# The velocity factors of the token sums in a ring of their own, and a weight chunk's high part made behind the first step of its group

## The edit

The velocity factors get a ring vel, placed behind h_sb, which ScalarE fills from steps with one copy per step, each issued behind the high parts of the step after. VectorE's sums read it. GpSimd's next factors wait for the transposes of three steps earlier instead of for the token sums of three steps earlier. In ScalarE's loop over groups the chunk's high part moves from behind the high parts of the group's third step to behind those of its first.

```diff
--- before.py
+++ after.py
@@ -149,6 +149,7 @@
 
         c1_lo = at_lo[:, 1:3].rearrange("p r k b -> p (r k b)")
         h_sb = sb("h_sb", [P, RING, D], F32, s1)
+        vel = sb("vel", [P, RING, C], F32, s1)
         chunk = sb("chunk", [P, CH], F32, s1)
 
         x_sb = chunk[:, 0:(T + 1) * (C - 1)].rearrange("p (t c) -> p t c", t=T + 1)
@@ -264,6 +265,7 @@
         s_yc = sem("s_yc")
         s_fin = sem("s_fin")
         s_tail = sem("s_tail")
+        s_vel = sem("s_vel")
         s_cb = sem("s_cb")
         s_xr = sem("s_xr")
         s_h2st = sem("s_h2st")
@@ -485,7 +487,7 @@
                 s = slot[:, j, :]
                 if isinstance(t, int) and t in (0, FIRST):
                     pool.wait_ge(s_pre, N_PRE // 2 if t < FIRST else N_PRE)
-                after(pool, s_acc, (t - RING + 1) * C if not isinstance(t, int) or t >= RING else 0)
+                after(pool, s_ta, t - RING + 1 if not isinstance(t, int) or t >= RING else 0)
                 nc.gpsimd.tensor_copy(s[:, O_V:SLOT], steps[:, t, K_V:PK]).then_inc(s_slot, 1)
                 nc.gpsimd.tensor_copy(
                     s[:, O_C1:O_C1 + 3 * C1_STEP].rearrange("p (r c) -> p r c", c=C1_STEP)[:, :, 0:C1],
@@ -611,6 +613,13 @@
                 nc.scalar.activation(at_xy[:, j, :, :], t5_ps[:, 0:2 * NB].rearrange("p (k b) -> p k b", k=2),
                                      ACT.Copy).then_inc(s_athi, 1)
 
+            def velocity(j, t):
+                if isinstance(t, int) and t in (0, FIRST):
+                    act.wait_ge(s_pre, N_PRE // 2 if t < FIRST else N_PRE)
+
+                after(act, s_acc, (t - RING + 1) * C if not isinstance(t, int) or t >= RING else 0)
+                nc.scalar.activation(vel[:, j, :], steps[:, t, K_V:K_V + C], ACT.Copy).then_inc(s_vel, 1)
+
             def split_chunk(i):
                 act.wait_ge(s_chunk, (i + 1) * 16)
                 nc.scalar.activation(w_hi[:, bass.ds(i * CH, CH)], chunk[:], ACT.Copy).then_inc(s_chi, 1)
@@ -622,17 +631,22 @@
                 split_tile(k)
             for t in range(1, 3):
                 high_parts(t % RING, t)
+                velocity(t - 1, t - 1)
             act.wait_ge(s_rawlo, N_LO[3])
             split_chunk(0)
             with act.Fori(0, CHUNKS - 1) as n:
                 i = n + 1
                 for j in range(RING):
                     high_parts(j, i * RING + j)
-                split_chunk(i)
+                    velocity((j - 1) % RING, i * RING + j - 1)
+                    if j == 0:
+                        split_chunk(i)
             with act.Fori(0, T // RING - CHUNKS) as n:
                 i = n + CHUNKS
                 for j in range(RING):
                     high_parts(j, i * RING + j)
+                    velocity((j - 1) % RING, i * RING + j - 1)
+            velocity((T - 1) % RING, T - 1)
 
 
             act.wait_ge(s_qk, 1)
@@ -839,6 +853,7 @@
             def tokens(i, j, t, u):
 
                 after(dve, s_hst[j], 16 * i)
+                dve.wait_ge(s_vel, t + 1)
                 for l in range(C):
                     if l % (C // HALVES) == 0:
                         dve.wait_ge(s_u, HALVES * t + l // (C // HALVES) + 1)
@@ -847,7 +862,7 @@
                     o = l % (C // HALVES) * D
                     nc.vector.scalar_tensor_tensor(
                         h_sb[:, j, :], u_ps[:, u, l // (C // HALVES), o:o + D],
-                        slot[:, j, O_V + l:O_V + l + 1], prev, ALU.mult, ALU.add).then_inc(s_acc, 1)
+                        vel[:, j, l:l + 1], prev, ALU.mult, ALU.add).then_inc(s_acc, 1)
 
             factor(0, 0)
             split_tile(0)
```

## The program it belongs to

```python
def step(levels, v):
    e = [v]
    for k in range(1, d):
        e.append(_outer(e[-1], v) / (k + 1))
    ...
_, sigs = jax.lax.scan(step, init, dx)     # dx: 63 steps, C = 8 channels
h = transpose(sigs) @ W.T + b
h = h + attention(layernorm(h))
h = h + feed_forward(layernorm(h))         # 64 experts, top 6, and a shared one
```

## Baseline

| | |
|---|---|
| median of 3 executions | 1688.9 us (1687.14 to 1689.51) |
| the profiled execution's own time | 1688.9 us |
| its span | 1687.1 us |
| PE (TensorE matmul) busy | 1657.5 us, 98% |
| DVE (VectorE) busy | 1295.0 us, 77% |
| POOL (GpSimd) busy | 993.2 us, 59% |
| ACT (ScalarE) busy | 835.3 us, 50% |
| granted TensorE clock, mean | 0.998 |

### Its profile

How to read it: one execution, slowest core, us unless ns; L and a number is a source line. 1 busy time by engine, 2 the same in 40 slices (tenths; PEclk the granted TensorE clock), 3 DMA queues, 4 the chain that set the end, 5 groups by cost and what they waited for, 6 DMA issues and landing times.

```text
span 1687.1 us, 30860 instructions
## 1 busy us (share of the span) xinstructions
PE 1657.5 (98%) x7927; PEld 1368.6 (81%) x7927; DVE 1295.0 (77%) x3012; ACT 835.3 (50%) x1462; POOL 993.2 (59%) x1127
## 2 busy tenths in 40 slices
PE   5999999999999999999999999999999999999998
PEld 4888888888879888888888888888888888888886
DVE  7888888888857777777777777777778777777765
ACT  2111111111126666666666566666656666666664
POOL 5666666665515655665665655566566556556565
PEclk9999999999999999999999999999999999999999
DMA  3111010000014646554655655565565565556463
GB/s 99 28 29 29 29 29 29 29 19 9 16 36 114 133 116 137 134 123 121 137 127 126 132 121 121 130 143 119 122 132 123 128 139 124 122 130 136 113 137 81
DMA packets 183230, 164.70 MB, mean 98 GB/s; under 512 B 90564, under 2 KB 118972, under 8 KB 183200
## 3 DMA queue, kind: packets, MB, share of 16 engines
q1 hardware_dynamic: 183200, 164.35, 42.7%
HBM read 149.82 MB, written 14.45 MB: 97 GB/s over the span
## 4 chain that ended last, share of the span: by engine, by line
PE 89%; DMA 4%; issue 2%; DVE 2%; POOL 2%; SPq 1%; ACT 0%; POOLq 0%; DVEq 0%
PE u_ps L1078 7%; PE u_ps L1080 7%; PE u_ps L1079 7%; PE x_ps L1224 7%; PE x_ps L1230 6%; PE x_ps L1234 6%; PE x_ps L1225 6%; PE y_ps L1263 6%; PE y_ps L1266 6%; PE x_ps L1238 6%; PE x_ps L1231 6%; PE y_ps L1264 6%; DMA cbb<-routing_weights 4%; PE u_ps L1100 3%; PE ta_ps L1087 2%
## 5 line engine op out<-in xcount | busy, mean ns | idle before, releaser
L563 POOL TENSOR_TENSOR scaled<-sig,cbb 128x512 f32<-128x512 f32 (+1 forms) x512 | 650.9, 1275 | 471.8 <-ACT sig L704 390.5
L1015 DVE TENSOR_TENSOR x_ps<-x_ps,scaled 128x512 f32<-128x512 f32 (+1 forms) x512 | 352.0, 687 | 243.2 <-POOL scaled L563 241.2
L710 ACT ACTIVATE hid_hi<-x_ps 128x512 fp32r<-128x512 f32 (+1 forms) x544 | 322.5, 593 | 231.7 <-DVE x_ps L1015 213.7
L704 ACT ACTIVATE sig<-x_ps 128x512 f32<-128x512 f32 (+1 forms) x544 | 321.4, 591 | 171.8 <-PE x_ps L1234 115.1
L1021 DVE TENSOR_TENSOR hid_lo<-x_ps,hid_hi 128x512 fp32r<-128x512 f32 (+1 forms) x544 | 365.3, 671 | 25.9 <-ACT hid_hi L710 25.3
L1224 PE MATMUL x_ps<-x_hi,w_hi 128*128 128x512 f32 (+1 forms) x544 | 224.7, 413 | 0.3 <-ACT sig L704 0.3
L609 ACT ACTIVATE at_hi<-ta_ps 128x512 fp32r<-128x512 f32 x63 | 37.8, 599 | 377.0 <-PE t_ps L1089 377.0
L1230 PE MATMUL x_ps<-x_hi,w_hi 128*128 128x512 f32 (+1 forms) x544 | 210.7, 387 | 0.5 <-DVE hid_lo L1021 0.4
L1266 PE MATMUL y_ps<-hid_lo,w_hi 128*128 128x512 f32 (+1 forms) x544 | 210.3, 387 | 0.7 <-DVE hid_lo L1021 0.7
L1234 PE MATMUL x_ps<-x_lo,w_hi 128*128 128x512 f32 (+1 forms) x544 | 210.4, 387 | 0.0
L1225 PE MATMUL x_ps<-x_hi,w_lo 128*128 128x512 f32 (+1 forms) x544 | 210.3, 386 | 0.0
(11 more groups left out here) (150 smaller groups left out, 2406.9 us busy)
## 6 DMA issues: line engine op xcount, KB each, us to landing
cbb<-routing_weights SPq DMA_DIRECT2D x240, 512.0 KB, 6.1
chunk<-ffw SPq DMA_DIRECT2D x16, 408.0 KB, 3.1
cbb<-routing_weights SPq DMA_DIRECT2D x14, 384.0 KB, 5.0
h_tokens<-h_sb SPq DMA_DIRECT2D x63, 64.0 KB, 1.5
h_attended<-h SPq DMA_DIRECT2D x32, 126.0 KB
h2c<-h_attended SPq DMA_DIRECT2D x60, 64.0 KB, 2.3
out<-y_sb SPq DMA_DIRECT2D x60, 64.0 KB, 3.7
h_tok<-h_tokens SPq DMA_DIRECT2D x30, 126.0 KB
```

Of the source, the lines that this page charges most:

```text
L563: nc.gpsimd.tensor_tensor(scaled[:, j, 0:w], sig[:, j, 0:w], cbb[:, k % 2, (q - 2) % BATCH, 0:w], ALU.mult).then_inc(s_sc, 1)
L704: nc.scalar.activation(sig[:, SIG_SLOT[q], 0:width(g)], x1_ps[:, q % 2, 0:width(g)], ACT.Silu).then_inc(s_silu, 1)
L710: nc.scalar.activation(hid_hi[:, k, 0:width(g)], x3_ps[:, X3_SLOT[q], 0:width(g)], ACT.Copy).then_inc(s_hi, 1)
L1015: nc.vector.tensor_tensor(hid, hid, factor, ALU.mult).then_inc(s_h, 1)
```

## Measured

Change in run time: +4.7%.

| | before | after |
|---|---|---|
| median | 1689.13 us (6 runs) | 1768.76 us (6 runs, 1766.9 to 1770.81) |
| ratio to before | | 1.0474, interval 1.0464 to 1.0485 |
| the profiled execution's own time | 1688.9 us | 1770.63 us |
| its span | 1687.1 us | 1768.7 us |
| PE busy | 1657.5 us, 98% | 1684.2 us, 95% |

The kernel became 4.7% slower, by 79.6 us. The feed-forward stage is what it was: behind the last store of the token stage (issued at 472.93 us before, at 554.55 us now) both profiled executions run for 1214.2 us more. The loss lies in the token stage, and there in the 15 groups of three steps in whose course a chunk is loaded. The timelines of the changed kernel, 300 to 330 us, first the sync engine's and ScalarE's, then VectorE's and TensorE's.

A forecast was written before the change was run, and what follows sets the result against it. TensorE was taken to set the token stage's pace, one step per 7.03 us; 15 stands of 4.4 us make 66 us, about 64 after VectorE's absorption, on 1689 us. Forecast 1754 us, range 1738 to 1782, chance of slower 0.94.

The forecast's parts named there:

- The mechanism of the wait: Token stage: in-order ScalarE waits for the chunk's load until 308.4 us, delaying second high parts, VectorE's a_sb and TensorE's transposes.
- The ring's 63 copies cost nothing: ScalarE, token stage: the 63 small copies filling the new ring cost nothing by themselves, fitting in its idle time.
- GpSimd's earlier start gains nearly nothing: Token stage: GpSimd running ahead of the token sums helps only engines TensorE does not wait for; nearly no gain.
- over 6 us of idle time on ScalarE before each high part: Token stage: ScalarE's idle time before each high part, over 6 us, given as why the ring's copies are free.
- TensorE stands about 4.4 us per group, 15 times, 66 us: Token stage transposes: a_sb ready near 313.7 us, wanted at 309.25; 4.4 us never recovered, 15 chunks, 66 us.
- The 0.2 us per group that VectorE was to absorb: Token stage: VectorE absorbs part of the delay in waits it had anyhow, perhaps 0.2 us each.
- The subtraction: Token-stage total: 66 us, less perhaps 0.2 us each absorbed by VectorE, was put at about 64 us.
- The way to end not slower: Steady loop: VectorE and ScalarE run far enough ahead to hide late high parts; 1689 us; within 0.2% had chance 0.04.
- TensorE's clock could drop in such gaps; then up to 1785 us: Token stage: should TensorE's clock drop in the gaps, the time could come to 1785 us; no separate chance given.

## Review

### Why the prediction came out as it did

The forecast was 1754 us, 1738 to 1782; 1768.8 us were measured, 79.6 us more than before where 65 had been forecast. The mechanism of the wait was the one forecast. Two sizes were off, and they partly cancelled: the wait was taken too long, and what TensorE's clock loses behind it was left out of the sum.

**The main cause.** ScalarE works in order. The change put the copy that makes a loaded chunk's high part ahead of the high parts of the group's second step, which VectorE and then TensorE need. The load is issued only when the group before has been stored. In one group of the changed kernel it was issued at 315.11 us of the trace and the copy started at 318.25, while the high parts that stand behind the copy had had their input since 313.4. They ran at 319.04. TensorE, which had no slack, stood 3.73 us, until VectorE had finished a_sb, the input of its next transposes; then it ran at half its clock for some 3 us. Over the 15 groups that makes 5.4 us each. With the high part alone put back behind the third step the kernel took 1689.35 us (before: 1688.1), with the move made alone in the old kernel 1776.2, and with the copy left in its new place but the load issued two steps earlier 1684.38. The three together show that the move makes the whole loss, and that it does so only through the load. The Trainium skill, in "PSUM — Partial Sum Buffer", section "Engine vs sequencer instructions", says of ScalarE's, VectorE's and GpSimd's queues that they are strict FIFO. The trace agrees: the high part with its input ready did not pass the copy that waited 10.83 us.

**Point by point.**

- *The ring's 63 copies cost nothing, and GpSimd's earlier start gains nearly nothing.* Right: with both kept and the high part put back the ratio was 1.0007 (0.9997 to 1.0017). The reason given, over 6 us of idle time on ScalarE before each high part, is nearly so: behind a chunk's copy it was 5.67 us. With the move made in the old kernel, thus without either, the time was 1776.2 us beside 1768.8 with both, but the clock was lower in most of its executions too, and the share of each is not shown.
- *TensorE stands about 4.4 us per group, 15 times, 66 us.* The right term, oversized: it stood 3.8 us each time (57.4 us in 15 times), and a group at full clock took 25.0 us instead of 21.4, so 3.6 us, or 54 us in all. From the load's issue to the end of a_sb 8.24 us passed (315.11 to 323.35) where about 8.5 were put together: the load, the high parts' start behind the copy's start (0.79 us, not 0.89) and VectorE's start behind them each took some 0.1 us less. And the load was issued 0.4 us earlier against TensorE's own course (4.48 us ahead of the time at which TensorE was free for the transposes, 4.08 before). The 0.2 us per group that VectorE was to absorb was about right: small delays of 0.3 us in each group of the kernel before are gone (21.4 us, where three steps back to back take 21.1). The subtraction was not: 66 less 15 times 0.2 is 63, not 64.
- *The way to end not slower: VectorE and ScalarE run far enough ahead to hide the late high parts.* They did not: VectorE stood for them in every group (5.57 us in the one above), and TensorE behind it.
- *TensorE's clock could drop in such gaps; then up to 1785 us.* This was held out as a possibility and left out of the likeliest case. That is the step that failed: the clock fell to half in 13 of the 15 groups and cost about 25 us. With TensorE kept busy by filler matmuls through the standing, the clock stayed full and the time fell to 1746.43 us, 22.3 us less. The kernel before already had such a place, and it was not priced. There TensorE, whose products had started 0.23 us apart from 24 us on, stood 2.94 us, and the first products behind it start 0.43 us apart (granted clock 0.50 from 30 to 33 us):

```profile
30.15 1.12 PE L1087 MATMUL ta_ps<-ident,a_sb 128*128 128x128 f32 x4 [2.94 <-DVE a_sb L828]
...
31.91 0.63 PE L1079 MATMUL u_ps<-ws_hi,at_lo 128*128 128x512 f32 x1
32.34 0.63 PE L1080 MATMUL u_ps<-ws_lo,at_hi 128*128 128x512 f32 x1
...
33.17 0.39 PE L1079 MATMUL u_ps<-ws_hi,at_lo 128*128 128x512 f32 x1
33.40 0.39 PE L1080 MATMUL u_ps<-ws_lo,at_hi 128*128 128x512 f32 x1
```

- *The sum.* By the trace 54 us of longer groups at full clock and 25 to 27 us of half clock make 79 to 81 us, against 79.6 us measured between medians and 81.7 us between the profiled executions. That the forecast of 65 came within 15 us of this is in part luck: about 10 us too many for the wait stood against about 25 us left out for the clock.

The Trainium skill, in "TensorE: Matmul & The Clock Gate", section "HAM oscillation — how this bites in real kernels", describes a like pattern: a wait for a load in every tile, behind which each tile starts at half clock, so that the price of the wait comes with a second one. The trace agrees for 13 of 15 groups, and disagrees for two, which kept the full clock behind a standing of nearly the same length.

### What to carry to other kernels

Before an operation that waits for a load is moved up in an in-order engine, compare when the load lands with when the next operation behind it is due. The engine's busy share says nothing of it: ScalarE was busy 16% of the time in this stage before the change (200 to 300 us). A wait of 4.06 us whose copy was done 1.12 us ahead of the next high parts cost nothing, and one of 10.83 us whose copy ended late cost, with the clock, 5.4 us per group on the mean. If the operation should stand early, issue the load earlier first. And if the engine held up is TensorE, add the half clock behind the gap to the gap itself: here it was nearly another half of it.

### What the runs showed of the hardware

- Behind standings of nearly equal length (3.67 to 3.99 us) in one execution TensorE's clock fell in three ways: not at all in two groups, for a shorter time in seven (mean clock of the group 0.94, about 1.7 us lost) and for a longer one in six (0.88, about 2.5 us lost). The length did not sort them: 3.67 and 3.79 us kept the full clock, 3.72 us lost it for the longer time and 3.99 us for the shorter. A single group would have given a wrong price for it.
- Filling 3.6 of the 3.8 us with matmuls whose result is not used kept the clock full (mean 1.000 in the profiled execution), and a standing of 0.48 us behind them did no harm.
- ScalarE starts an activation about 0.1 us before the one ahead of it has ended (318.25 + 0.89 = 319.14, next start 319.04), so that copies in a row cost less than the sum of their durations.
